# A row of maxima turned one head earlier, and the last steps before the loop of a fused attention and feed-forward block put in another order

**Trace summary.** How to read it: one execution, slowest core, us unless ns; L and a number is a source line. 1 busy time by engine, 2 the same in 40 slices (tenths; PEclk the granted TensorE clock), 3 DMA queues, 4 the chain that set the end, 5 groups by cost and what they waited for, 6 DMA issues and landing times.

```text
span 678.1 us, 12573 instructions
## 1 busy us (share of the span) xinstructions
PE 654.9 (97%) x3690; PEld 552.5 (81%) x3690; DVE 544.4 (80%) x1345; ACT 457.2 (67%) x1013; POOL 411.8 (61%) x591
## 2 busy tenths in 40 slices
PE   8889999999999999899999998999999989999997
PEld 7778888878888888788888887888888876778886
DVE  6796889998887779988879689978887688655767
ACT  3587887777676667876766668767765785842541
POOL 7978688687565657775666658765766475520000
PEclk9999999999999999999999999999999998999999
DMA  8545436333525332144332331135362524269895
GB/s 284 204 155 196 155 107 195 114 91 92 152 76 130 106 109 67 45 142 125 105 112 75 101 103 49 54 102 176 93 204 88 156 87 107 65 172 334 301 335 203
DMA packets 62591, 94.40 MB, mean 139 GB/s; under 512 B 12092, under 2 KB 24380, under 8 KB 62396
## 3 DMA queue, kind: packets, MB, share of 16 engines
q1 hardware_dynamic: 62524, 93.59, 44.4%
HBM read 59.09 MB, written 25.82 MB: 125 GB/s over the span
## 4 chain that ended last, share of the span: by engine, by line
PE 71%; POOL 11%; DVE 7%; issue 4%; DMA 4%; ACT 2%; SPq 1%; DVEq 0%; POOLq 0%; ACTq 0%
PE bank L1439 22%; PE bank L1336 14%; PE bank L1376 8%; PE bank L1415 5%; PE bank L1397 5%; PE bank L1361 4%; PE bank L1464 4%; PE bank L1465 4%; POOL rr L618 4%; PE bank L1348 4%; POOL pp L638 2%; POOL rb L627 2%; DVE pp L1054 1%; POOL ra L624 1%; DVE bank L1076 1%
## 5 line engine op out<-in xcount | busy, mean ns | idle before, releaser
L638 POOL TENSOR_SCALAR_AFFINE_SELECT pp<-pp 128x256 fp32r<-128x256 f32 x256 | 110.5, 444 | 144.0 <-DVE pp L1054 143.8
L1076 DVE CUSTOM_DVE_ANT_0 bank<-bank,msk_w 128x128 f32<-128x128 f32 (+3 forms) x256 | 121.0, 508 | 39.9 <-PE bank L1397 39.6
L1054 DVE TENSOR_TENSOR pp<-pf,pp 128x512 fp32r<-128x512 f32 (+1 forms) x192 | 134.4, 700 | 5.1 <-ACT pp L769 4.9
L768 ACT ACTIVATE pf<-bank 128x512 f32<-128x512 f32 (+1 forms) x192 | 100.7, 525 | 33.6 <-PE bank L1361 30.9
L618 POOL TENSOR_TENSOR rr<-ss,half 128x8 f32<-128x8 f32 x64 | 108.3, 1693 | 19.3 <-DVE ss L1022 19.0
L1336 PE MATMUL bank<-wq,xnt_h 128*128 128x384 f32 x512 | 112.3, 341 | 7.7 <-DVE qn L1034 7.2
L769 ACT ACTIVATE pp<-bank 128x512 fp32r<-128x512 f32 (+1 forms) x192 | 100.9, 526 | 0.0
L1376 PE MATMUL bank<-pp,va 128*65 128x512 f32 (+3 forms) x512 | 98.4, 311 | 1.5 <-POOL pp L638 1.3
L1439 PE MATMUL bank<-xnt_h,wgu 128*128 128x512 f32 x352 | 98.1, 400 | 0.6 <-DVE g L1104 0.5
L1336 PEld LDWEIGHTS bank<-wq,xnt_h 128*128 128x128 f32 x512 | 88.5, 188 | 12.0 <-issue 10.0
L1439 PE MATMUL bank<-xnt_l,wgu 128*128 128x512 f32 x352 | 96.5, 396 | 0.0
(11 more groups left out here) (83 smaller groups left out, 1190.4 us busy)
## 6 DMA issues: line engine op xcount, KB each, us to landing
wgu<-wg_dram SPq DMA_DIRECT2D x66, 256.0 KB, 3.1
hf_dram<-g SPq DMA_DIRECT2D x44, 256.0 KB, 3.2
hf_raw<-hf_dram SPq DMA_DIRECT2D x16, 512.0 KB, 7.1
wg_dram<-wgu SPq DMA_DIRECT2D x22, 256.0 KB, 2.7
xr<-x SPq DMA_DIRECT2D x16, 256.0 KB, 4.1
oh<-oraw SPq DMA_DIRECT2D x64, 64.0 KB, 2.0
ol<-oraw SPq DMA_DIRECT2D x64, 64.0 KB, 2.0
s_dram<-s_sb SPq DMA_DIRECT2D x16, 256.0 KB, 2.0
```

Of the source, the lines that this page charges most:

```text
L638: op = pool.affine_select(pp[:, :, a:a + P], pp[:, :, a:a + P], [[0, 2], [1, P]], ALU.is_ge, 0.0, base=0, channel_multiplier=-1)
L768: act.activation(pf[:, tile], bank[:, 0:w], ACT.Exp, scale=SCALE)
L1054: dve.tensor_tensor(pl[:, tile], pf[:, tile], ph[:, tile].bitcast(F32), ALU.subtract).then_inc(pl_ok, 1)
L1076: op = dve.tensor_tensor_reduce(bank[:, a * w:(a + 1) * w], bank[:, a * w:(a + 1) * w], msk_w[:, N - w:N], 1.0, -3.0e38, ALU.add, ALU.max, ...
```

**Starting point.**

| quantity | value |
|---|---|
| median time | 680.59 us |
| the profiled execution's own time | 679.9 us |
| its span in the trace | 678.1 us |
| PE (TensorE matmuls) busy | 654.9 us, 97% |
| DVE (VectorE) busy | 544.4 us, 80% |
| ACT (ScalarE) busy | 457.2 us, 67% |
| POOL (GpSimd) busy | 411.8 us, 61% |
| granted TensorE clock | 0.996 of full speed |
| PE busy from 30 to 50 us (end of the fill) | 8.50 and 8.80 of each 10 us |
| PE busy from 200 to 300 us (the loop) | 97.58 of 100 us |
| PE's waits for others, 64 to 600 us | 11.9 us, of them 7.2 us for `qn` of DVE, ten waits, the longest 1.0 us |

**Task.**

```python
xn = _layernorm(x)                                   # x: (4, 512, 512)
# attention, 16 heads of 32
q, k, v = jnp.split(jnp.einsum('bnh,hm->bnm', xn, w_qkv), 3, axis=-1)   # then reshaped to heads
q, k = rmsnorm(q, q_gamma), rmsnorm(k, k_gamma)
q = q * cos + rotate_half(q) * sin
k = k * cos + rotate_half(k) * sin
scores = jnp.where(mask, jnp.einsum('bhqd,bhkd->bhqk', q, k) / np.sqrt(HD), NEG)
attn = jax.nn.softmax(scores, axis=-1)
s = jnp.einsum('bnh,hm->bnm', (attn @ v), w_out)
# feed-forward, 1408 hidden, integer weights with a scale per row
g = _silu(down(_silu(gate(xn)) * up(xn)))
return x + s * g
```

**Patch.** In `SM_OPS` and the four lists beside it, the `TURN` step of the fourth tile (k = 3) comes right behind head 0's maximum instead of behind head 1's; head 1's maximum then stands where head 2's stood, and head 2's and head 3's stand together in the last place. The DMA of the row waits for one maximum less. In the fill, each engine's order is changed around tiles 2, 3 and 4.

```diff
-SM_OPS = [..., [(0,), (1,), TURN, (2,), (3,)]]
+SM_OPS = [..., [(0,), TURN, (1,), (2,), (3,)]]
...
-        SM_A, SM_B, SM_C = [(0,), (0,), (0,), (0, 1)], [(), (1,), (1,), (3,)], [(), (), (2, 3), (4,)]
-        SM_T = [(), (), (), (2,)]
+        SM_A, SM_B, SM_C = [(0,), (0,), (0,), (0,)], [(), (1,), (1,), (2,)], [(), (), (2, 3), (3, 4)]
+        SM_T = [(), (), (), (1,)]
...
-                wait(sp, sm_ok, sm_count(r, c) + 3)
+                wait(sp, sm_ok, sm_count(r, c) + 2)
...   SyncE, fill
                 first_batch(3)
+                m0_out(0, 3, 0)
                 first_batch(4)
-                m0_out(0, 3, 0)
                 first_batch(5)
...   ScalarE, fill
                 turned_k(2)
+                turned(3)
                 gate(2)
+                turned_k(3)
                 gu_weights(3)
-                turned(3)
                 t_high(4, 0)
+                first_square(6)
                 gu_weights(4)
-                turned_k(3)
+                turned(4)
+                turned_k(4)
                 split_w(2)
-                turned(4)
-                first_square(6)
-                turned_k(4)
                 split_w(3)
                 gu_weights(5)
...   VectorE, fill
                 rope_sum(3, 1)
-                squares(5, 1)
+                maxima(0, 1, (1,))
                 unit_rms(4, 0)
-                maxima(0, 1, (1,))
                 t_low(3, 1)
                 maxima(0, 2, (0,))
+                squares(5, 1)
+                maxima(0, 2, (1,))
                 rope_sum(4, 0)
-                maxima(0, 2, (1,))
-                gated(2)
                 maxima(0, 2, (2,))
-                t_low(4, 0)
                 maxima(0, 2, (3,))
-                unit_rms(5, 1)
                 maxima(0, 3, (0,))
                 maxima(0, 3, (1,))
+                gated(2)
+                t_low(4, 0)
+                unit_rms(5, 1)
                 maxima(0, 3, (2,))
-                rope_sum(5, 1)
                 maxima(0, 3, (3,))
                 maxima(0, 3, (4,))
+                rope_sum(5, 1)
                 first_v(5)
...   TensorE, fill
                 maxima(0, 2, (3,))
-                turn(0, 4, 0)
                 maxima(0, 3, (0,))
                 maxima(0, 3, (1,))
+                turn(0, 4, 0)
+                gate_half(3)
                 turn(0, 4, 1)
                 maxima(0, 3, (2,))
                 maxima(0, 3, (3,))
                 maxima(0, 3, (4,))
-                gate_half(3)
```

More of the change, by code:

```diff
@@ L37 @@
 TURN = ()
-SM_OPS = [[(0, 1, 2, 3)], [(0, 1), (2, 3)], [(0,), (1,), (2,), (3,)], [(0,), (1,), TURN, (2,), (3,)]]
+SM_OPS = [[(0, 1, 2, 3)], [(0, 1), (2, 3)], [(0,), (1,), (2,), (3,)], [(0,), TURN, (1,), (2,), (3,)]]
 SM_BASE = [sum(len(o) for o in SM_OPS[:t]) for t in range(TB)]
```

**Forecast.** TensorE was taken to bound the loop, and the order of TensorE's and VectorE's mutual waits the fill's end. 680.6 + 3.1 (fill) + 0.8 (ScalarE) - 0.5 (won back) + 0.4 (loop) = 684.4 us, 8 times in 10 between 682.2 and 686.2.

**After the run.** Run time went up by 0.95%.

The changed kernel takes 686.93 us (median of 4 runs, 686.68 to 687.35) against 680.66 us before (680.32 to 681.55): ratio 1.0095, 95% interval 1.0082 to 1.0109, so 6.3 us slower. The forecast was 684.4 us with 682.2 to 686.2: the right side, but too small; the measured time lies above the range.

What follows compares the result with a forecast made beforehand.

Steps and rivals of the forecast that it cites:

- The waits for turn 4: End of the fill: turn 4 starts near 43.2 us instead of 40.08, leaving TensorE idle for some 2.5 us.
- The late gate step: End of the fill: three successive VectorE maxima delay the gate matmuls from 46.67 to near 49.7 us, plus 3.1 us.
- ScalarE's term: First beat: both weight splits behind the last key copy make ScalarE's copy about 4 us later, costing another 0.5 to 1 us.
- The loop's term: Loop: a moved 0.69 us maximum costs 0.3 us per batch, about 1 us, less eased contention; 0.4 in the sum.
- What would be won back: Behind the fill: what follows takes back perhaps 0.5 us of the loss.
- The rival: First beats absorb the fill's delay and the loop's earlier subtraction removes waits for the normalised tile: 679.5 us; no separate chance.

**Why the prediction was right in its direction and wrong in its size.**

**The main cause.** The new order of the fill puts TensorE's steps right behind the VectorE steps that they need, so TensorE waits about 3 us more around 40 to 52 us; its clock then falls to half, twice, for about 10 us together, which costs about as much again. Shown: with 15 unused products put into the waits, the clock stayed at 1.00 there and the kernel took 683.65 us instead of 686.93 us, against 680.63 us before: 3.3 us for the clock, 3.0 us for the waits.

**The waits for turn 4: right.** The step was that tile 4's turn would stand behind a chain of maximum, row's turn, copy, gate step and low part on VectorE, would start near 43.2 us and leave TensorE idle for 2.5 us. It started at 42.80 us, with waits of 1.22 and 1.30 us. With turn 4, its operand and the gate step put back alone, the kernel took 684.42 us instead of 686.93.

**The late gate step: right mechanism, nearly the size.** The step was that three maxima behind the gate half would push the first beat's gate matmuls from 46.67 to 49.7 us. With the clock held by nine unused products they began at 50.13 us, 3.5 us late instead of 3.1. In the changed kernel they began at 51.64 us, as the slow clock stretched the gate half ahead of the maxima. With the gate half of the fill put back alone behind the last maxima, the kernel took 685.64 us, against 680.31 us before in the same series, and the waits for the last maxima's turn and the gate step were gone.

**The missing term: the step that failed.** The sum 680.6 + 3.1 + 0.8 - 0.5 + 0.4 priced every matmul behind the waits at its duration before the change. The rows after show two stretches at a clock of about 0.50 (44 to 47 us and 51 to 57 us), in which a gate half takes 3.2 and 3.6 us instead of 1.9. The missing term is 3.3 us, measured by the run with the products put in; the waits themselves were forecast as 3.1 us and measured as 3.0 us. The terms for ScalarE and the loop, 0.8 and 0.4 us, were not found where the forecast put them; that they moved the sum nearer to the measured time was luck.

**ScalarE's term, 0.5 to 1 us: wrong in place.** The step was that both weight splits behind the last key copy would make the key turn of the first beat wait. It waits 0.32 us for ScalarE before, not at all after, and 0.29 us with the clock held. Where ScalarE's order did hold TensorE up was earlier: with turn 4 and the gate half of the fill both put back, turn 4 waited 0.78 us for an operand that VectorE could only make after ScalarE's part, and that kernel took 683.25 us against 680.31 us. How much of these 2.9 us ScalarE's order alone is worth was not run apart and stays open.

**The loop's term, 0.4 us: wrong in place.** The step was that VectorE's moved maximum would cost 0.3 us in each batch, about 1 us, less an amount for contention that no row gave. With the earlier row's turn alone, and the fill's written order as before, the shift against the kernel before was 0.8 us at 120 us and 0.7 us at 577 us: between the two the moved maximum cost nothing. That kernel took 681.17 us against 680.63, and its half microsecond fits the end of the fill, where the row's turn, now directly behind its maximum, waited 1.19 us and TensorE fell 0.4 us behind; the other 0.4 us of the shift stood there at 10 us, ahead of every change.

**What would be won back, 0.5 us: not seen beyond 0.2 us.** The step was that what follows the fill takes back some of its loss. The first beat ended 6.8 us late and the last turn of maxima in the loop came 6.6 us late. TensorE is the bound of the loop, as was said, so the fill's loss stays to the end. The rival, a time of 679.5 us because the loop would wait less for the normalised tile, did not come: these waits are 7.2 us before and 7.3 us after, ten each.

**What to carry to other kernels.**

When a reordering opens waits on TensorE, price two things: the waits, and the matmuls behind them, which may run at half the clock; here the second was as large as the first. Read the granted clock in windows of 1 us around a change of order, before looking for waits elsewhere. Behind a step of VectorE put TensorE work that doesn't need it: here a turn placed directly behind the maximum that it reads, with its successor waiting for VectorE too, left TensorE idle for 2.5 us, with the same number of instructions.

**What the runs showed of the hardware that was not expected.**

The clock fell without any wait over 1 us: in the kernel with turn 4 and the gate half of the fill put back, the waits ahead of it were 0.78 and 0.94 us, with TensorE busy 0.53 and 0.25 us in the two microseconds from 40 to 42. With turn 4 alone put back, the same two waits of 0.78 and 0.94 us stood there, TensorE was busy 0.36, 0.42 and 0.64 us from 40 to 43, and the clock stayed at 1.00. Nor did it fall behind a wait of 1.19 us in the kernel in which only the turn of head 0's maxima was moved.

A second pair says the same. Waits of 0.61, 0.38 and 1.47 us ahead of the first beat's gate half left the clock at 1.00 in the profiled run with nine unused products, and with turn 4 put back the same three waits were followed by 0.50. Nor does one order always give one clock: with turn 4 put back, three runs took 684.02 to 684.67 us at mean clocks of 0.994 to 0.997, and a fourth 687.69 us at 0.989. What decides in such a case stays open.

Added matmuls that nobody reads made the kernel faster by 3.3 us.
